# The causal mask added by products in the scores' own row tiles, in place of products with a 128x128 identity

## The chip, the cores and the metric

One NeuronCore of one Trainium2 chip runs the whole program. The metric is the device time of one execution in microseconds (us), lower is better; the number given for a kernel is the median of several runs.

## What is computed

The program chains a conditional FFN, an attention block with a mixture of experts, a LoRA layer and a second mixture. Only the attention is touched. For each of 32 batches of 256 tokens, with 16 heads of width 16 that share 4 key/value heads:

```python
attn = jnp.einsum('bqhd,bkhd->bhqk', q, k) * scale
causal = jnp.tril(jnp.ones((S, S), dtype=bool))
attn = jnp.where(causal, attn, jnp.float32(-jnp.inf))
attn = jax.nn.softmax(attn, axis=-1)
out = jnp.einsum('bhqk,bkhd->bqhd', attn, v).reshape(B, S, C)
```

The kernel gets the softmax's shift (the maximum of each row of masked scores) from one set of score products, and the exponentials from a second set with the keys on the partitions.

## The kernel before, in words

`attention_phase` is written out by hand, one pass of `body(i)` per batch on each engine, so the order of the code is the order of the engine's instructions. TensorE (PE) works on two batches in a pass: it makes the masked scores of batch i+1, in three rounds r = 0, 1, 2 (`scores`), and the turned scores, the weighted values and the projections of batches i, i-1 and i-2.

A round of `scores` has two parts. First come the score products (L1727), float32 with 16 rows of contraction. Each of the four key/value heads g has its operands on partitions 32g to 32g+15, so its products lie in row tile g of the PE array (32 rows by 128 columns), and its results go to a PSUM bank of its own, `slot(2r+1, g)` of the six banks of `ring`. Rounds 0 and 1 do the second 128 queries against 256 keys, two heads a bank; round 2 does the first 128 queries against 128 keys, four heads a bank. Then the mask is added to the last 128 keys of each head by one product a bank (L1731): stationary a bfloat16 identity `identb`, 128x128, moving `maskb`, which holds 0 or -1e30 for each query and key, once for each head. Four such products a round, each with an increment of `scores_done`.

VectorE (DVE) waits for `scores_done` and takes the negated maximum of each bank (L1248, `neg_max`, four a round), which increments `max_done`. PE waits for `max_done` in two kinds of places: before it turns the maxima (`turn_max`, L1777), and before it writes a bank of `ring` again, above all at the start of each `turned_scores` (L1747). The turned maxima go by ScalarE (ACT) or DVE and a DMA into the queries' tile (`shift_in`), which `turned_scores` also waits for.

After the mask products of a round, PE goes on with products that use the whole array: transposes of the normed rows (round 0, L1788 `normed`), of the attention's values (round 1, L1782), of the attention's output (round 2, L1788 `o`).

The constants come in the first phase, the conditional FFN: SyncE (SP) issues their 15 loads (`load_constants`, L196 to L198) between the loads of the FFN's first weights and activations, and ACT casts `identb` and `maskb` in the FFN's batches 20 and 21 (`weights_high`).

Of the kernel before, what the change touches and what calls it, by code (L numbers as in the profile page):

```python
# [14 lines left out]
P = 128  # L15
# [55 lines left out]

class AttentionConstants:

    LOADS = 15
    HIGHS = 5 + 4 * KT
    LOWS = 2 + 4 * KT

    def __init__(self, nc, ctx, sem):
        def sb(name, shape, dt=F32):
            return ctx.enter_context(nc.sbuf_tensor(name, shape, dt))  # L80

        self.ident = sb("at_ident", [P, P])
        self.identb = sb("at_identb", [P, P], BF16)
        self.mask = sb("at_mask", [P, P])
        self.one_rows = sb("one_rows", [P, 1])
        self.maskb = sb("maskb", [P, G, P], BF16)
        self.norm = sb("at_norm", [P, KT])
        self.norm_q = sb("at_norm_q", [P, KT])
        self.wqk_raw = sb("wqk_raw", [P, KT, QB + 1, P])
        self.wqk_hi = sb("wqk_hi", [P, KT, QB + 1, P], F32R)  # L90
        self.wqk_lo = sb("wqk_lo", [P, KT, QB + 1, P], F32R)
        self.wv_raw = sb("wv_raw", [P, KT, VW])
        self.wv = sb("wv", [P, KT, 2 * VW], F32R)
        self.wo_raw = sb("wo_raw", [P, KT, D])
        self.wo_hi = sb("wo_hi", [P, KT, D], F32R)
        self.wo_lo = sb("wo_lo", [P, KT, D], F32R)
        self.norm2 = sb("norm2", [P, KT])
        self.gate_raw = sb("gate_raw", [P, KT, EM])
        self.gate = sb("gate", [P, KT, 2 * EM], F32R)
        self.earlier_raw = sb("earlier_raw", [P, P])  # L100
        self.earlier = sb("earlier", [P, P], BF16)
        self.ones = sb("ones", [P, P], BF16)
        self.iota = sb("expert_iota", [P, EM])
        self.region = sb("region", [P, EM])
        self.rules = sb("rules", [P, RULES])
        self.tile_index = sb("tile_index", [1, 3 * TILES0])
        self.own_row = sb("own_row", [P, EM])
        self.const_in = sem("at_const_in")
        self.w_hi_done = sem("at_w_hi_done")
        self.w_lo_done = sem("at_w_lo_done")  # L110


def cond_ffn_phase(nc, sem, x_t, w_ug, w_dn, cond, c0, at, front, norm_w, w_qk, one_rows, w_v, w_o, ident_in, mask_in, route_consts):

    UG = 2 * KT * H0
    DN = HT0 * D
    with ExitStack() as ctx:
# [63 lines left out]
        @block.sync  # L181
        def _(sp):
            sp.dma_start(cond_sb[:], cond).then_inc(cond_in, 16)

            def load_x(j, par):
                i = 2 * j + par
                until(sp, x_hi_done, i - 1)
                alone(sp)
                until(sp, x_lo_done, i - 1)
                sp.dma_start(x_raw[par][:], x_t[bass.ds(i, 1)].rearrange("b p k s -> (b p) k s")).then_inc(x_in[par], 16)  # L190

            load_x(0, 0)
            sp.wait_ge(cond_max, 6)

            def load_constants():
                for dst, src in ((at.wqk_raw, w_qk), (at.one_rows, one_rows), (at.wv_raw, w_v), (at.wo_raw, w_o), (at.norm, norm_w), (at.ident, ident_in), (at.mask, mask_in),  # L196
                                 *zip((at.norm2, at.gate_raw, at.earlier_raw, at.iota, at.region, at.rules, at.tile_index, at.own_row), route_consts)):
                    sp.dma_start(dst[:], src).then_inc(at.const_in, 16)  # L198

            def picked(i):  # L200
                return sp.value_load(expert_row[0:1, bass.ds(i, 1)], min_val=0, max_val=E0 - 1)

            def load_up_gate(j, par):
                i = 2 * j + par
                e = picked(i)

                until(sp, ug_hi_done, 2 * i - 2)
                alone(sp)
                until(sp, ug_lo_done, i - 1)
                sp.dma_start(ug_raw[par][:], w_ug[bass.ds(e, 1)].rearrange("e p n -> (e p) n")).then_inc(ug_in[par], 16)  # L210

            def load_down(j, par):
                i = 2 * j + par
                e = picked(i)
                until(sp, dn_hi_done, 2 * i - 2)
                alone(sp)
                until(sp, dn_lo_done, i - 1)
                sp.dma_start(dn_raw[par][:], w_dn[bass.ds(e, 1)].rearrange("e p n -> (e p) n")).then_inc(dn_in[par], 16)

            load_up_gate(0, 0)  # L220
            load_x(0, 1)
            load_up_gate(0, 1)
            load_down(0, 0)
            load_constants()
            load_up_gate(1, 0)
            load_x(1, 0)
            load_down(0, 1)
            load_up_gate(1, 1)
            load_x(1, 1)
            load_down(1, 0)  # L230
            def load_pair(j):
                load_up_gate(j, 0)
                load_x(j, 0)
                load_down(j - 1, 1)
                load_up_gate(j, 1)
                load_x(j, 1)
                load_down(j, 0)

            with sp.Fori(2, PAIRS - WRITTEN_OUT) as j:
                load_pair(j)  # L240
            for b in range(Front.BATCHES):
                sp.wait_ge(c0_out[b], 16)
                front.load(sp, b)
            for j in range(PAIRS - WRITTEN_OUT, PAIRS):
                load_pair(j)
            load_down(PAIRS - 1, 1)
            sp.wait_ge(front.a_free, 1)
            front.move_odd_heads(sp, 0, front.q_t[0])
            sp.wait_ge(c0_done, B)
            sp.dma_start(c0[B - 1:B].rearrange("b p t d -> (b p) t d"), c0_sb[1][:]).then_inc(c0_last, 16)  # L250

        @block.scalar
        def _(act):
# [50 lines left out]
            def weights_high(n):  # L304
                if n == 0:
                    act.wait_ge(at.const_in, 16 * at.LOADS)
                    nc.scalar.activation(at.norm_q[:], at.norm[:], ACT.Copy, scale=HD ** -0.5).then_inc(at.w_hi_done, 1)
                    nc.scalar.activation(at.identb[:], at.ident[:], ACT.Copy).then_inc(at.w_hi_done, 1)
                elif n == 1:
                    nc.scalar.activation(at.maskb[:], at.mask[:].unsqueeze(1).broadcast_to([P, G, P]), ACT.Copy).then_inc(at.w_hi_done, 1)  # L310
                    nc.scalar.activation(at.earlier[:], at.earlier_raw[:], ACT.Copy).then_inc(at.w_hi_done, 1)
                elif n in (2, 4):
                    t = n // 2 - 1
                    act.wait_ge(at.w_hi_done, 1)
                    nc.scalar.activation(at.wqk_hi[:, t, 0:QB], at.wqk_raw[:, t, 0:QB], ACT.Copy, scale=at.norm_q[:, t:t + 1]).then_inc(at.w_hi_done, 1)
                    nc.scalar.activation(at.wqk_hi[:, t, QB], at.wqk_raw[:, t, QB], ACT.Copy, scale=at.norm[:, t:t + 1]).then_inc(at.w_hi_done, 1)
                elif n in (3, 5):
                    t = n // 2 - 1
                    nc.scalar.activation(at.wv[:, t, 0:VW], at.wv_raw[:, t], ACT.Copy, scale=at.norm[:, t:t + 1]).then_inc(at.w_hi_done, 1)
                    nc.scalar.activation(at.gate[:, t, 0:EM], at.gate_raw[:, t], ACT.Copy, scale=at.norm2[:, t:t + 1]).then_inc(at.w_hi_done, 1)  # L320
                elif n == 6:
                    nc.scalar.activation(at.wo_hi[:], at.wo_raw[:], ACT.Copy).then_inc(at.w_hi_done, 1)
# [396 lines left out]
def attention_phase(nc, sem, c0, at, front, x, sums, sorted_rows, results, routes, shared, we_source, later_weights, shared_sources, ended):  # L719

    with ExitStack() as ctx:
# [981 lines left out]
        def _(pe):  # L1703
# [4 lines left out]
            def scores(i, r):  # L1708
# [13 lines left out]
                for c, j in enumerate(heads_):  # L1722
                    for g in range(NKV):
                        rows = slice(32 * g, 32 * g + HD)
                        if r and c == 0 and g >= 2:
                            until(pe, exp_done, no_more_than(times(12, i, 4 * r + g - 1), 12 * B))
                        nc.tensor.matmul(slot(2 * r + 1, g)[:, c * keys:(c + 1) * keys], q_t[n][rows, j, q * P:(q + 1) * P], k_t[n][rows, 0:keys],  # L1727
                                         start=(c == 0), stop=False)
                for g in range(NKV):
                    out = slot(2 * r + 1, g)[:].rearrange("p (c s) -> p c s", s=keys)[:, :, q * P:(q + 1) * P]  # L1730
                    nc.tensor.matmul(out, at.identb[:], at.maskb[:, 0:len(heads_), :], start=False, stop=True).then_inc(scores_done, 1)  # L1731

            def turned_scores(i, r):

# [1408 lines left out]
def block_program(nc, t):  # L3143

    with ExitStack() as ctx:
# [22 lines left out]
        def passing_later_sem(name):  # L3168
# [2 lines left out]

        front_banks = ExitStack()
        front = Front(nc, ctx, front_banks, passing_later_sem, at, c0)
        cond_ffn_phase(nc, passing_sem, t["x_t"], t["w_ug"], t["w_dn"], t["cond"], c0, at, front, t["attn_norm_w"], t["w_qk"], t["one_rows"], t["w_v"], t["w_o"], t["ident"], t["causal"],
                       [t[n] for n in ("ffn_norm_w", "moe_gate_w", "earlier", "expert_iota", "region", "rules", "tile_index", "own_row")])
        routes = Routes(nc, ctx, moe_w_in)
        logits = ctx.enter_context(nc.sbuf_tensor("route_logits", [P, TT, B * E1], F32))
# [16 lines left out]
def lay_out(inputs):  # L3194
# [13 lines left out]
    def by_slice(b):  # L3208
# [32 lines left out]
        "expert_gu": np.concatenate([by_rows(a[F1 + "Wg"]), by_rows(a[F1 + "Wu"])], 2),  # L3241
        "expert_d": by_rows(a[F1 + "Wd"]),
        "ident": eye,
        "causal": np.where(later, MASKED, 0.0).astype(np.float32),
        "expert_iota": to_all(np.arange(EM, dtype=np.float32)),
        "earlier": later.astype(np.float32),
        "region": to_all(REGION * np.arange(EM, dtype=np.float32)),
# [22 lines left out]
```

## Time and profile before

| | |
|---|---|
| median of 3 runs | 2123.16 us (2119.22 to 2128.04) |
| span of the profiled execution | 2121.4 us |
| PE busy in it | 2043.6 us, 96% |
| DVE, ACT, POOL busy | 1352.5, 1116.8, 966.6 us |
| attention phase | about 297 to 955 us |
| FFN phase ahead of it | to about 295 us |

The profile is of one execution; its span lies 1.8 us under the median of the runs. Times in a timeline row are start and length of a stretch of like instructions, merged, in us from the span's start; brackets hold the idle time ahead of it and what ended it. "Busy" for PE is modelled and includes the time in which products overlap in the array, so the spacing of starts tells more than the length of one.

### The profile page before, as it was taken

Reading aid. Unit: us, or ns where it says so; the run is one execution under the profiler, and the core shown is the slowest. Engines: PE = TensorE matmul, PEld = TensorE weight load, DVE = VectorE, ACT = ScalarE, POOL = GpSimd, SP = SyncE. Lnnn points to the kernel's source line nnn. Section 1 sums busy time; section 2 is a strip of 40 time slices with the busy share of each in tenths; the row PEclk is TensorE's granted clock in tenths of the full one; section 3 lists DMA queues with packets and bytes.
Section 4 is the critical chain, followed back from the end, with each engine's and each line's share of the span. In section 5 each row is a group of like instructions: output and inputs, shape, how many; then the busy total and the mean of one; then the engine's idle time right before and its main releaser. Section 6 shows DMA issues by size and latency. Waiting matters only on the chain. (4 is left out here: it accounts for less than half of the span.)

```text
span 2121.4 us, 47931 instructions
## 1 busy us (share of the span) xinstructions
PE 2043.6 (96%) x16392; PEld 1739.7 (82%) x16392; DVE 1352.5 (64%) x2818; ACT 1116.8 (53%) x2219; POOL 966.6 (46%) x1062
## 2 busy tenths in 40 slices
PE   7999989999999999989979999999899999999997
PEld 7999975666666666659978999999888888888886
DVE  7888955667667667774636777788645454545452
ACT  6777745666666666655543333344344444444442
POOL 0000003356556556546634444444255656565653
PEclk9999998999999999989989999999999999999999
DMA  7667711123233233228964444544245454545442
GB/s 289 265 262 264 264 51 42 57 97 100 87 104 108 88 103 94 69 89 291 310 216 147 147 149 151 171 144 153 88 106 113 95 114 94 114 93 115 91 87 30
DMA packets 134528, 289.21 MB, mean 136 GB/s; under 512 B 23009, under 2 KB 64738, under 8 KB 128098
## 3 DMA queue, kind: packets, MB, share of 16 engines
q1 hardware_dynamic: 84322, 176.99, 24.9%
q0 software_dynamic: 50048, 110.14, 20.2%
q8 instruction: 96, 1.57, 0.3%
q14 instruction: 62, 0.51, 0.1%
HBM read 186.90 MB, written 95.42 MB: 133 GB/s over the span
## 5 line engine op out<-in xcount | busy, mean ns | idle before, releaser
L1248 DVE TENSOR_REDUCE neg_max<-ring 128x2 f32<-128x512 f32 (+1 forms) x384 | 250.4, 683 | 89.9 <-PE ring L1731 88.0
L1041 POOL TENSOR_SCALAR_AFFINE_SELECT weights_diag<-weights_diag 128x512 f32<-128x512 f32 x256 | 157.5, 640 | 266.4 <-ACT weights_diag L1139 266.4
L2903 POOL DMA_INDIRECT out<-q_t,row_put x128 | 201.7, 1576 | 158.8 <-ACT q_t L2967 132.4
L3041 DVE TENSOR_TENSOR ex_hid<-ex_up_ps,gelu 128x512 f32<-128x512 f32 x128 | 86.9, 688 | 173.2 <-ACT gelu L2951 160.9
L2951 ACT ACTIVATE gelu<-ex_gate_ps 128x512 f32<-128x512 f32 x128 | 76.1, 596 | 188.5 <-PE ex_up_ps L62 183.7
L2374 POOL DMA_INDIRECT picked_rows<-results,lo_row_now x128 | 134.5, 1051 | 56.0 <-issue 29.6
L1139 ACT ACTIVATE weights_diag<-ring 128x512 f32<-128x512 f32 x256 | 138.5, 600 | 20.4 <-PE ring L1747 14.5
L60 PE MATMUL ex_down_ps<-ex_dn_lo,ex_hid_hi 128*128 128x256 f32 x512 | 144.4, 282 | 2.8 <-issue 2.8
L61 PE MATMUL ex_down_ps<-ex_dn_hi,ex_hid_lo 128*128 128x256 f32 x512 | 144.4, 282 | 0.0
L62 PE MATMUL ex_down_ps<-ex_dn_hi,ex_hid_hi 128*128 128x256 f32 x512 | 144.3, 282 | 0.0
L1049 POOL DMA_INDIRECT sorted_rows<-h_sb,row_now x128 | 126.6, 989 | 35.0 <-issue 35.0
L360 POOL DMA_DIRECT2D c<-c_sb x31 | 17.1, 552 | 273.3 <-DVE c_sb L430 273.3
L1727 PE MATMUL ring<-k_t,q_t 16*128 16x128 f32 (+1 forms) x2048 | 120.5, 348 | 10.2 <-DVE neg_max L1248 5.2
L1139 ACT ACTIVATE weights_full<-ring 128x512 f32<-128x512 f32 x128 | 66.1, 604 | 105.2 <-PE ring L1747 66.9
L1747 PE MATMUL ring<-q_t,k_t 17*128 17x512 f32 x768 | 111.5, 651 | 2.9 <-DVE neg_max L1248 2.5
L1727 PEld LDWEIGHTS ring<-k_t,q_t 16*128 16x128 f32 x2048 | 86.9, 189 | 31.9 <-issue 23.4
L3034 DVE TENSOR_TENSOR ex_xt_lo<-ex_turned,ex_xt_hi 128x512 fp32r<-128x512 f32 x64 | 41.2, 686 | 106.5 <-ACT ex_xt_hi L2945 98.6
L2958 ACT ACTIVATE ex_hid_hi<-ex_hid 128x512 fp32r<-128x512 f32 x128 | 79.1, 628 | 41.7 <-DVE ex_hid L3041 37.9
L2421 ACT ACTIVATE ht_hi<-turned 128x512 fp32r<-128x512 f32 x32 | 19.1, 598 | 154.6 <-PE turned L2708 154.6
L60 PEld LDWEIGHTS ex_down_ps<-ex_dn_lo,ex_hid_hi 128*128 128x128 f32 x512 | 96.2, 188 | 4.6 <-issue 3.3
L61 PEld LDWEIGHTS ex_down_ps<-ex_dn_hi,ex_hid_lo 128*128 128x128 f32 x512 | 96.4, 188 | 1.4
L62 PEld LDWEIGHTS ex_down_ps<-ex_dn_hi,ex_hid_hi 128*128 128x128 f32 x512 | 96.6, 189 | 0.0
(404 smaller groups left out, 7513.8 us busy)
## 6 DMA issues: line engine op xcount, KB each, us to landing
ug_raw<-in_w_ug SPq DMA_DIRECT2D x32, 1028.0 KB, 5.0
dn_raw<-in_w_dn SPq DMA_DIRECT2D x32, 640.0 KB
q_t<-sorted_rows SPq DMA_DIRECT2D x136, 128.0 KB
moe_w<-in_expert_gu SPq DMA_DIRECT2D x16, 1024.0 KB
results<-c0n POOLq DMA_DIRECT2D x33, 256.0 KB
x_raw<-in_x_t SPq DMA_DIRECT2D x32, 256.0 KB, 5.0
c0n<-c SPq DMA_DIRECT2D x32, 256.0 KB, 4.7
c0r<-c SPq DMA_DIRECT2D x32, 256.0 KB
```

The costliest lines, as they stand in the source:

```text
L60: nc.tensor.matmul(out, lhs_hi, rhs_lo, start=start, stop=False)
L61: nc.tensor.matmul(out, lhs_lo, rhs_hi, start=False, stop=False)
L62: return nc.tensor.matmul(out, lhs_hi, rhs_hi, start=False, stop=stop)
L1041: nc.gpsimd.affine_select(part, part, [[0, G], [1, P]], ALU.is_ge, 0.0, base=0, channel_multiplier=-1).then_inc(kept_done, 1)
L1049: nc.gpsimd.indirect_dma_start(out=sorted_rows, out_offset=to, in_=h_sb[b[1] % 4][:, t, :], in_offset=None).then_inc(scattered[b[1] % 2], 16)
L1139: nc.scalar.activation(tile[:, g, :], slot(2 * r, g)[:], ACT.Exp).then_inc(exp_done, 1)
L1248: nc.vector.tensor_reduce(out, src, AX_X, ALU.max, negate=True).then_inc(max_done, 1)
L1727: nc.tensor.matmul(slot(2 * r + 1, g)[:, c * keys:(c + 1) * keys], q_t[n][rows, j, q * P:(q + 1) * P], k_t[n][rows, 0:keys], start=(c == 0 ...
L1747: nc.tensor.matmul(slot(2 * r, g)[:], k_t[n][rows, k * P:(k + 1) * P], q_t[n][rows, :, q * P:(q + 1) * P], start=True, stop=True).then_inc ...
L2374: nc.gpsimd.indirect_dma_start(out=picked[par][:, n, :], out_offset=None, in_=results, in_offset=bass.IndirectOffsetOnAxis(ap=row_now[par] ...
L2903: nc.gpsimd.indirect_dma_start(out=out_rows, out_offset=bass.IndirectOffsetOnAxis(ap=at, axis=0), in_=eo[c][:, n, :], in_offset=None, comp ...
L3041: nc.vector.tensor_tensor(hid[f % 2][:], up_ps[f % 2][:], gelu[f % 2][:], ALU.mult).then_inc(hid_done, 1)
```

## The change

The four products a round with the identity become sixteen, in the row tiles that the score products use. A new constant `placeb` holds, in each group of 32 partitions, four stationary matrices of 32 rows by 128 columns: number n puts row p of the group at query 32n + p. The mask constant is now the same 32-row pattern in each group: -1e30 where the column is above p. For each block n of 32 queries, and in it for each g, one product adds the pattern to the columns from 32n to the end, so the blocks have 128, 96, 64 and 32 columns a head. Block n of bank g runs in row tile g. Only the four products of the last block increment `scores_done`. `placeb` needs one load more, 128x512 float32, staged in a tile that is not in use yet, and its cast is over 512 columns instead of 128.

```diff
-    LOADS = 15
+    LOADS = 16
-        self.identb = sb("at_identb", [P, P], BF16)
+        self.placeb = sb("at_placeb", [P, NKV, P], BF16)
...
-(at.ident, ident_in), (at.mask, mask_in),
+(at.ident, ident_in), (at.mask, mask_in), (front.q_t[1][:, 0:2, :], place_in),
...
-nc.scalar.activation(at.identb[:], at.ident[:], ACT.Copy).then_inc(at.w_hi_done, 1)
+nc.scalar.activation(at.placeb[:].rearrange("p n c -> p (n c)"), front.q_t[1][:, 0:2, :].rearrange("p j s -> p (j s)"), ACT.Copy).then_inc(at.w_hi_done, 1)
...
-                for g in range(NKV):
-                    out = slot(2 * r + 1, g)[:].rearrange("p (c s) -> p c s", s=keys)[:, :, q * P:(q + 1) * P]
-                    nc.tensor.matmul(out, at.identb[:], at.maskb[:, 0:len(heads_), :], start=False, stop=True).then_inc(scores_done, 1)
+                for n in range(NKV):
+                    left_ = (NKV - n) * 32
+                    for g in range(NKV):
+                        rows = slice(32 * g, 32 * g + 32)
+                        out = slot(2 * r + 1, g)[:].rearrange("p (c s) -> p c s", s=keys)[:, :, q * P + 32 * n:(q + 1) * P]
+                        last = nc.tensor.matmul(out, at.placeb[rows, n, :], at.maskb[rows, 0:len(heads_), 0:left_], start=False, stop=(n == NKV - 1))
+                        if n == NKV - 1:
+                            last.then_inc(scores_done, 1)
...
-        "causal": np.where(later, MASKED, 0.0).astype(np.float32),
+        "causal": np.where(np.arange(P)[None, :] > np.arange(P)[:, None] % 32, MASKED, 0.0).astype(np.float32),
```

The first place is PE, rounds 2 and 0 of a pass in the middle of the attention, before (each row is one kind of product with its count; sizes are of the output):

```order
 L1727 MATMUL ring<-k_t,q_t 128x128 x16
 L1731 MATMUL ring<-maskb,at_identb 128x512 x4
 L1788 MATMUL piece_b<-at_ident,o 128x128 x4
 L1768 MATMUL piece_a<-weights_diag,v 32x512 x4
 L1747 MATMUL ring<-q_t,k_t 128x512 x4
```

The same place of the change, where lines behind L1731 have moved by three or five (L1793 is the old L1788, L1773 the old L1768, L1752 the old L1747):

```order
 L1727 MATMUL ring<-k_t,q_t 128x128 x16
 L1734 MATMUL ring<-maskb,at_placeb 128x512 x4
 L1734 MATMUL ring<-maskb,at_placeb 128x4x96 x4
 L1734 MATMUL ring<-maskb,at_placeb 128x4x64 x4
 L1734 MATMUL ring<-maskb,at_placeb 128x4x32 x4
 L1793 MATMUL piece_b<-at_ident,o 128x128 x4
 L1773 MATMUL piece_a<-weights_diag,v 32x512 x4
 L1752 MATMUL ring<-q_t,k_t 128x512 x4
```

Nothing else on PE moves; four products became sixteen ahead of the transposes, and the change from row tiles to the whole array now stands behind the mask products instead of ahead of them. Rounds 0 and 1 read the same with two heads (128x2x128 before; 128x2x128, 128x2x96, 128x2x64 and 128x2x32 now).

The second place is SP's queue in the FFN's first microseconds, where the loads of the constants stand; the difference reads:

```order
 L198 DMA at_ident<-in_ident 128x128
 L198 DMA at_mask<-in_causal 128x128
+L198 DMA q_t<-in_place 128x512
 L198 DMA norm<-in_ffn_norm_w 128x2
 L198 DMA gate_raw<-in_moe_gate_w 128x16
```

The load of 128x512 stands ahead of eight more constants and of the FFN's loads for its third batch; the rest of the queue keeps its order.

## Rows read from the trace of the kernel before

**Rows 1.** The page's first part: busy us, share of the span, instructions.

```profile
span 2121.4 us, 47931 instructions
PE 2043.6 (96%) x16392; PEld 1739.7 (82%) x16392; DVE 1352.5 (64%) x2818; ACT 1116.8 (53%) x2219; POOL 966.6 (46%) x1062
```

**Rows 2.** Busy us in a stretch (PE, PEld, DVE, ACT, POOL), then granted clock, DMA.

```profile
500.00:600.00 100.00, 100.00 (x987) 65.22 (x988) 69.35 (x192) 62.27 (x151) 56.43 (x73) 1.00 0.31 97
```

**Rows 3.** All waits of PE from 345 to 918 us: total, times, longest.

```profile
PE ring L1727 <- DMA q_t<-q_t: 0.3, 1, 0.3
PE ring L1727 <- issue: 0.2, 1, 0.2
```

**Rows 4.** Groups by line and shape, PE: busy us, mean ns, idle before.

```profile
L1731 PE MATMUL ring<-maskb,at_identb 128*128 128x256 bf16 x256 | 40.6, 283 | 0.0
L1731 PE MATMUL ring<-maskb,at_identb 128*128 128x512 bf16 x128 | 34.0, 389 | 0.0
L1788 PE MATMUL piece_b<-at_ident,o 128*128 128x128 f32 x128 | 19.7, 278 | 0.3 <-DVE logits L1341 0.3
L1836 PE MATMUL piece_b<-chosen,ones 128*128 128x8 bf16 x64 | 3.9, 166 | 0.0
```

**Rows 5.** Timeline of a round 0: start us, length us, engine, line.

```profile
619.66 1.15 PE L1727 MATMUL ring<-k_t,q_t 16*128 16x256 f32 x16
...
620.74 0.61 PE L1731 MATMUL ring<-maskb,at_identb 128*128 128x256 bf16 x4
621.06 1.29 DVE L1248 TENSOR_REDUCE neg_max<-ring 128x2 f32<-128x512 f32 x2 [0.32 <-PE ring L1731]
...
621.18 0.60 PE L1788 MATMUL piece_b<-at_ident,normed 128*128 128x128 f32 x4
```

**Rows 6.** Timeline, PE, the last row-tile step of that L1727 alone.

```profile
620.42 0.39 PE L1727 MATMUL ring<-k_t,q_t 16*128 16x256 f32 x3
```

**Rows 7.** Timeline of the round 2 ahead of it, up to the next turned scores.

```profile
613.36 1.17 PE L1727 MATMUL ring<-k_t,q_t 16*128 16x128 f32 x32
614.47 1.04 PE L1731 MATMUL ring<-maskb,at_identb 128*128 128x512 bf16 x4
614.90 1.29 DVE L1248 TENSOR_REDUCE neg_max<-ring 128x4 f32<-128x512 f32 x2 [1.97 <-PE ring L1731]
615.34 0.60 PE L1788 MATMUL piece_b<-at_ident,o 128*128 128x128 f32 x4
...
616.87 1.14 PE L1747 MATMUL ring<-q_t,k_t 17*128 17x512 f32 x8
```

**Rows 8.** Timeline, PE: from row tiles to transposes, without the mask between.

```profile
603.55 1.14 PE L1747 MATMUL ring<-q_t,k_t 17*128 17x512 f32 x8
604.62 0.66 PE L1788 MATMUL piece_b<-at_ident,h_sb 128*128 128x128 f32 x4
605.12 0.60 PE L1782 MATMUL piece_a<-at_ident,ot_sb 128*128 128x128 f32 x4
```

**Rows 9.** The lines' own views, L1747 and L1727: duration ns min/median/max, first, last start.

```profile
L1747 PE MATMUL ring<-q_t,k_t x768: 587/692/1218, 316.5 to 952.9; 17*128 17x512 f32 x192
...
L1727 PE MATMUL ring<-k_t,q_t x2048: 270/374/788, 298.7 to 936.5; 16*128 16x128 f32 x94, 16*128 16x256 f32 x93
```

**Rows 10.** Timeline, PE: small bfloat16 products on the whole array.

```profile
611.38 0.24 PE L1836 MATMUL piece_b<-chosen,ones 128*128 128x8 bf16 x4
```

**Rows 11.** Timeline, PE: two places at the attention's start that wait.

```profile
305.94 2.09 PE L1727 MATMUL ring<-k_t,q_t 16*128 16x256 f32 x16 [4.61 <-DVE neg_max L1248]
...
316.54 1.14 PE L1747 MATMUL ring<-q_t,k_t 17*128 17x512 f32 x8 [0.73 <-DVE neg_max L1248]
```

**Rows 12.** Timeline of the FFN's start: ACT and PE.

```profile
22.53 0.63 ACT L258 ACTIVATE x_hi<-x_raw 128x512 fp32r<-128x512 f32 x1 [1.27 <-DMA x_raw<-in_x_t]
...
28.65 0.39 PE L60 MATMUL ps_up<-x_lo,ug_hi 128*128 128x256 f32 x1 [0.22 <-DVE hid L412]
```

**Rows 13.** Busy us in a stretch of the FFN's start, columns as in rows 2.

```profile
20.00:53.00 33.00, 32.78 (x274) 32.58 (x273) 30.51 (x42) 26.55 (x48) 1.88 (x3) 1.00 0.81 303
```

More of the change, by code:

```diff
@@ L110, in __init__, with cond_ffn_phase @@
         self.w_lo_done = sem("at_w_lo_done")
-def cond_ffn_phase(nc, sem, x_t, w_ug, w_dn, cond, c0, at, front, norm_w, w_qk, one_rows, w_v, w_o, ident_in, mask_in, route_consts):
+def cond_ffn_phase(nc, sem, x_t, w_ug, w_dn, cond, c0, at, front, norm_w, w_qk, one_rows, w_v, w_o, ident_in, mask_in, place_in, route_consts):
     UG = 2 * KT * H0
@@ L195, in load_constants @@
             def load_constants():
-                for dst, src in ((at.wqk_raw, w_qk), (at.one_rows, one_rows), (at.wv_raw, w_v), (at.wo_raw, w_o), (at.norm, norm_w), (at.ident, ident_in), (at.mask, mask_in),
+                for dst, src in ((at.wqk_raw, w_qk), (at.one_rows, one_rows), (at.wv_raw, w_v), (at.wo_raw, w_o), (at.norm, norm_w), (at.ident, ident_in), (at.mask, mask_in), (front.q_t[1][:, 0:2, :], place_in),
                                  *zip((at.norm2, at.gate_raw, at.earlier_raw, at.iota, at.region, at.rules, at.tile_index, at.own_row), route_consts)):
@@ L3173, in block_program @@
         front = Front(nc, ctx, front_banks, passing_later_sem, at, c0)
-        cond_ffn_phase(nc, passing_sem, t["x_t"], t["w_ug"], t["w_dn"], t["cond"], c0, at, front, t["attn_norm_w"], t["w_qk"], t["one_rows"], t["w_v"], t["w_o"], t["ident"], t["causal"],
+        cond_ffn_phase(nc, passing_sem, t["x_t"], t["w_ug"], t["w_dn"], t["cond"], c0, at, front, t["attn_norm_w"], t["w_qk"], t["one_rows"], t["w_v"], t["w_o"], t["ident"], t["causal"], t["place"],
                        [t[n] for n in ("ffn_norm_w", "moe_gate_w", "earlier", "expert_iota", "region", "rules", "tile_index", "own_row")])
@@ L3243, in lay_out @@
         "ident": eye,
-        "causal": np.where(later, MASKED, 0.0).astype(np.float32),
+        "causal": np.where(np.arange(P)[None, :] > np.arange(P)[:, None] % 32, MASKED, 0.0).astype(np.float32),
+        "place": (np.arange(P)[:, None, None] % 32 + 32 * np.arange(NKV)[None, :, None] == np.arange(P)[None, None, :]).astype(np.float32).reshape(P, 2, S),
         "expert_iota": to_all(np.arange(EM, dtype=np.float32)),
```

## The prediction

> **What bounds the kernel now.** I read the page first: PE is busy 96% of the span, the others 64% or less [rows 1]. Then a stretch in the middle of the attention: there PE is busy 100.00 of 100 us at the full granted clock, while DVE has 30 us to spare, ACT and POOL about 38 and 44 [rows 2]. The list of waits says the same from the other side: from 345 to 918 us PE waits 0.5 us in all [rows 3]. So in this stretch a microsecond taken from PE's products is a microsecond of the kernel, unless a wait takes its place. The first passes wait for DVE's maxima [rows 11]; there the same saving is worth nothing.
>
> **What the mask costs now.** Spacing of starts is read from a merged row as (length - one product)/(count - 1). The 256-column mask products come every (0.61 - 0.28)/3 = 0.11 us [rows 4, 5], the 512-column ones every (1.04 - 0.39)/3 = 0.22 us [rows 4, 7]: 0.42 ns a column. The float32 transposes of 128 columns come every (0.60 - 0.28)/3 = 0.11 us as well [rows 4, 7], so float32 goes at 0.85 ns a column. Sixteen float32 score products of 256 columns would need 3.5 us at that rate one after the other; they take 1.08 [rows 5]. They run four abreast, one in each row tile, and three starts of a step lie within 0.02 us [rows 6].
>
> The last step of round 0 starts at 620.42 and streams 0.22 us, to 620.64; the mask starts at 620.74. The 0.10 between is the switch from row tiles to the whole array. With 4 x 0.11 for the masks the transposes begin at 621.18: 0.54 us from the last score column to the first transpose [rows 5]. Round 1 has the same products. In round 2 the last step starts at 614.53 - 0.27 = 614.26 (0.27 is the shortest product of that line), streams to 614.37, and the transposes begin at 615.34: 0.97 us [rows 7, 9].
>
> **What it will cost.** The new products need no switch behind the score products, since they lie in the same row tiles. If four run abreast at 0.42 ns a column, a round of two heads streams 256, 192, 128 and 64 columns: 0.11 + 0.08 + 0.05 + 0.03 = 0.27 us; four heads take 0.53. The switch now stands ahead of the transposes. The trace has that very pair: the last step of L1747 starts 0.59 us ahead of its end at 604.69, at 604.10, and streams 512 x 0.85 ns = 0.43, to 604.53 [rows 8, 9]; transposes then start at 604.62 and take 0.06 us longer than elsewhere (0.66 against 0.60). So 0.15 us. A round of two heads then costs 0.27 + 0.15 = 0.42 instead of 0.54, the round of four 0.53 + 0.15 = 0.68 instead of 0.97. Saved: 0.12 + 0.12 + 0.29 = 0.53 us a pass. Twenty-nine passes (1 to 29) make the scores of a next batch in the stretch that PE bounds: -15.4 us.
>
> No row shows bfloat16 in row tiles, so this has bounds. From the best end, what I took: nothing but streaming. From the worst, two. First, the steps of 64 columns may not be reached: small products with weights of their own come every (0.24 - 0.17)/3 = 0.025 us on the whole array [rows 4, 10]; if that held across row tiles, sixteen would take 0.40 us, rounds 0 and 1 would lose 0.01 each and round 2 would keep its 0.29, which is 0.27 a pass, -7.8 us. Second, four abreast may not go faster than the score products do, 0.85 ns a column: 0.53 + 0.15 = 0.68 and 1.07 + 0.15 = 1.22, a loss of 0.14, 0.14 and 0.25 a pass, +15.4 us. I take the best end, since [rows 6] is the nearest row: three products, each with weights of its own, start within 0.02 us there, which 0.025 each would not allow.
>
> The Trainium skill speaks against the change at this point: "TensorEngine Tiling (Array Packing)", section "Instruction Overhead", gives a fixed overhead of about 60 cycles for each product and advises against taking a tiling factor from a dimension that is already small, and "TensorE: Matmul & The Clock Gate" (section "Wait — 56ns, not 53.3ns?") gives a floor of about 25 ns between starts. By that rule the sum would be that of the first worst end, -7.8 us; the whole-array row agrees with it, the row-tile row does not.
>
> **What is late next.** DVE now begins its first maximum of round 2 0.43 us after the first mask, while the other three are still being made [rows 7]. Now all four banks end together: the last block of the first bank starts at 614.37 + 0.21 + 0.16 + 0.11 = 614.85 and ends about 0.22 later (0.05 of streaming on 0.17 for a product of almost no columns [rows 4]), so the maximum starts at 615.11 instead of 614.90. The pair that `turned_scores` waits for ends at 616.40 instead of 616.19. PE would be there at 616.58 instead of 616.87. A margin of 0.68 shrinks to 0.18: no wait yet. In round 0 the first maximum can start at 620.64 + 0.24 + 0.03 + 0.17 = 621.08, as now. The turned maxima's DMA loses 0.29 of the 3.5 us between L1727's round 2 and L1747 [rows 7]; PE's list of waits has no such wait in the middle [rows 3].
>
> In the first two passes PE waits for the maxima, 4.6 and 0.7 us at two of the places [rows 11], and each such chain starts with a mask: about 0.2 us later, some three times, less what the rounds that do not wait save. I put +0.5 (0 to 0.8).
>
> The load of 256 KB for `placeb` is not free. At the FFN's start ACT waits 1.27 us for the activations of the third batch, which are queued behind the constants, and the chain from there (the cast, the high parts behind it, DVE's low parts and hidden products) ends in a wait of PE, 0.22 us, after which PE is full [rows 12, 13]. At 303 GB/s the load takes 0.87 us of the queue [rows 13]: +0.9, between 0 (if the queue has room) and 1.4 (with the half microsecond that SP needs to issue it). The cast over 512 columns instead of 128 adds about 0.3 us to ACT once; ACT has 6 us free in 33 [rows 13], so nothing, and 0.3 if that cover were gone. 1152 products more in the instruction stream: nothing, by the idle 0.0 ahead of the groups in [rows 4].
>
> **Sum.** -15.4 + 0.5 + 0.9 = -14.0 us on the profiled span of 2121.4, 2107.4; the median of the runs stands 1.8 above that span, so 2109.2.
>
> **The rivals.**
> A, the forecast: 2109.2, 0.66% faster.
> B, short steps held up: sixteen starts at 0.025 us apart [rows 10], -7.8 + 1.4 = -6.4, 2116.8. For it: every row of small products on the whole array. Against: [rows 6]. If it is the weight load of each tile that lasts 0.11 us, a step of the float32 round 2, rounds 0 and 1 still save 0.03 each: 2114.5. (The Trainium skill's rule above gives B's price.)
> C, four abreast go no faster in bfloat16 than in float32, because the four banks take results at no more than 0.85 ns a column: +15.4 + 1.4 = +16.8, 2140. A pass saves 0.54 + 0.54 + 0.97 - 3 x 0.15 - 2560 columns; from 0.61 ns a column on that no longer pays the 1.4 us. For it: no row-tile row is faster than 0.85. Against: those rows are all float32, which has the same 0.85 on the whole array.
> D, a wait takes the saving back: if the maxima of round 2 begin 0.4 us later rather than 0.2, the margin of 0.18 is gone, and each further 0.1 costs 2.9 us; with the whole of round 2's 0.29 lost, -14.0 + 8.4 = -5.6, 2117.6; rounds 0 and 1 remain. For it: DVE idles 1.97 us for this mask [rows 7]. Against: the sum above.
> E, the start and the first passes cost twice what I put: 2110.6, inside A's spread.
>
> **How the numbers follow.** A 0.50, B 0.25, C 0.12, D 0.10, the rest 0.03. The runs before spread 0.4%, and about 0.5% (10.6 us) is what a measurement of this kernel can tell from no change. A lies on the faster side of that bound in eight cases of ten, B in one of ten, D in none: faster 0.43, same 0.44, slower 0.13. The range leaves out C and the far ends: 2103 (A with no price at the start, and the lower of the three runs) to 2122 (D at its worst with the ramp at its end). A's own range is 2105 to 2113.
>
> **What would show it.** Right: in the middle of the attention sixteen mask products in 0.27 to 0.30 us of starts in rounds 0 and 1, 0.48 to 0.55 in round 2, no mask later than 0.01 us behind the last score step's stream; transposes behind them at 0.66; passes 0.5 us shorter; PE's waits there still under 1 us. B would show blocks of 64 and 128 columns as far apart as those of 256; C would show steps of 0.22 and 0.16; D a wait of L1752 (the old L1747) for `neg_max` in the middle; the start's price shows in the FFN's third batch. What makes it wrong most easily is the rate of bfloat16 in four row tiles, which no row shows.

## The result and the profile after

| | before | changed |
|---|---|---|
| median of 8 runs each, side by side | 2124.46 us (2118.14 to 2128.23) | 2115.18 us (2111.37 to 2118.46) |
| ratio | | 0.9952, 95% interval 0.9938 to 0.9967 |
| span of the profiled execution | 2121.4 us | 2109.7 us |
| median, a second series | 2124.11 us (21 runs) | 2113.53 us (6 runs), ratio 0.9949, 0.9932 to 0.9966 |

The change makes the kernel 0.5% faster: 9.3 us by the first medians, 10.6 by the second. The forecast was 14.0.

The page's first part of the changed kernel, to be read beside [rows 1], and a stretch in the middle of the attention beside [rows 2] (columns as there):

```profile
span 2109.7 us, 50236 instructions
PE 2036.1 (97%) x17544; PEld 1752.2 (83%) x17544; DVE 1347.3 (64%) x2818; ACT 1117.4 (53%) x2219; POOL 963.0 (46%) x1062
...
500.00:600.00 100.00, 100.00 (x1185) 67.70 (x1185) 70.39 (x200) 64.26 (x154) 57.27 (x74) 1.00 0.31 99
```

PE runs 1152 products more and still has no free microsecond in the middle. A round 1, a round 2 and a round 0 on the timeline of the changed kernel, the last two to be read beside [rows 7] and [rows 5]:

```profile
605.66 1.32 PE L1727 MATMUL ring<-k_t,q_t 16*128 16x256 f32 x16
606.63 0.64 PE L1734 MATMUL ring<-maskb,at_placeb 32*128 32x256 bf16 x16
607.20 0.66 PE L1787 MATMUL piece_a<-at_ident,ot_sb 128*128 128x128 f32 x4
...
613.26 1.17 PE L1727 MATMUL ring<-k_t,q_t 16*128 16x128 f32 x32
614.26 0.72 PE L1734 MATMUL ring<-maskb,at_placeb 32*128 32x512 bf16 x16
614.91 0.66 PE L1793 MATMUL piece_b<-at_ident,o 128*128 128x128 f32 x4
615.00 1.29 DVE L1248 TENSOR_REDUCE neg_max<-ring 128x4 f32<-128x512 f32 x2 [2.18 <-PE ring L1734]
616.50 1.14 PE L1752 MATMUL ring<-q_t,k_t 17*128 17x512 f32 x8
...
619.28 1.15 PE L1727 MATMUL ring<-k_t,q_t 16*128 16x256 f32 x16
620.25 0.46 PE L1734 MATMUL ring<-maskb,at_placeb 32*128 32x256 bf16 x16
620.64 0.66 PE L1793 MATMUL piece_b<-at_ident,normed 128*128 128x128 f32 x4
```

From a round's first score product to the transposes it is 1.36 us in round 0, where it was 619.66 to 621.18, 1.52 [rows 5], and 1.65 in round 2, where it was 613.36 to 615.34, 1.98 [rows 7]. Round 1 takes 1.54 now (605.66 to 607.20). Before, it took 1.70:

```profile
605.65 1.33 PE L1727 MATMUL ring<-k_t,q_t 16*128 16x256 f32 x16
606.91 0.61 PE L1731 MATMUL ring<-maskb,at_identb 128*128 128x256 bf16 x4
607.35 0.60 PE L1782 MATMUL piece_a<-at_ident,ot_sb 128*128 128x128 f32 x4
```

The transposes behind each are 0.66 long instead of 0.60: the switch from row tiles to the whole array, which moved behind the masks, as in [rows 8]. So a round gives 0.10, 0.10 and 0.27 us, 0.47 by these rounded rows. The passes say the same more exactly. The starts of round 0 in the fourth pass and in the last one stand 28 passes apart, before and after:

```profile
360.84 0.93 PE L1727 MATMUL ring<-k_t,q_t 16*128 16x256 f32 x12 [0.29 <-DMA q_t<-q_t]
...
918.93 0.93 PE L1727 MATMUL ring<-k_t,q_t 16*128 16x256 f32 x12 [0.24 <-issue]
```

```profile
366.98 0.88 PE L1727 MATMUL ring<-k_t,q_t 16*128 16x256 f32 x9 [0.82 <-ACT weights_diag L1139]
...
911.06 1.10 PE L1727 MATMUL ring<-k_t,q_t 16*128 16x256 f32 x13 [0.25 <-issue]
```

558.09 us became 544.08: 0.50 us a pass, 14.0 in all. But look at where the rows begin. The first scores of the attention start at 298.66 before and 298.58 after:

```profile
298.66 1.15 PE L1727 MATMUL ring<-k_t,q_t 16*128 16x256 f32 x16 [1.82 <-PEq L117]
```

```profile
298.58 1.84 PE L1727 MATMUL ring<-k_t,q_t 16*128 16x256 f32 x16 [1.81 <-PEq L117]
```

The fourth pass starts 62.2 us later before and 68.4 us later after. The first three passes, the ramp, lost 6.2 us in this pair of profiles. (The spans differ by 11.7 us and not by 14.0 - 6.2 = 7.8: the rest, from the start of the last pass to the end, was 1202.5 us before and 1198.6 after. The profiles of this document have 1197 to 1203 there, whatever the masks, so I put none of it down to the change.) The windows over the ramp, before and then after, show with what:

```profile
298.00:352.00 54.00, 44.01 (x356) 28.54 (x356) 25.48 (x54) 20.20 (x46) 12.71 (x24) 0.78 0.13 41
```

```profile
298.00:352.00 54.00, 45.64 (x388) 31.29 (x388) 22.12 (x45) 18.07 (x42) 10.06 (x20) 0.59 0.13 41
...
330.00:340.00 10.00, 10.00 (x60) 7.71 (x61) 3.36 (x7) 2.87 (x7) 0.15 (x1) 0.50 0.01 2
```

The column before the DMA share is the granted clock, a mean over its two levels, 2.4 GHz (1.00) and 1.2 GHz (0.50). At 0.78, PE was at half clock for 0.44 x 54 = 24 us of the stretch; at 0.59, for 44. From 330 to 340 us PE of the changed kernel is busy without a break and at half clock throughout.

### The profile page after: what moved, and what is told of

The parts are those of the page before. It is cut to its first block and busy times, and to the rows that moved or that the text cites. A ratio compares the mean times of both kernels' runs of the same rounds, so it can differ in the third digit from the quotient of the medians.

```text
span 2109.7 us, 50236 instructions
## 1 busy us (share of the span) xinstructions
PE 2036.1 (97%) x17544; PEld 1752.2 (83%) x17544; DVE 1347.3 (64%) x2818; ACT 1117.4 (53%) x2219; POOL 963.0 (46%) x1062
## 5 line engine op out<-in xcount | busy, mean ns | idle before, releaser
L1727 PE MATMUL ring<-k_t,q_t 16*128 16x128 f32 (+1 forms) x2048 | 124.0, 356 | 9.1 <-DVE neg_max L1248 4.3
L1752 PE MATMUL ring<-q_t,k_t 17*128 17x512 f32 x768 | 112.7, 657 | 3.7 <-DVE neg_max L1248 3.3
L1727 PEld LDWEIGHTS ring<-k_t,q_t 16*128 16x128 f32 x2048 | 89.4, 194 | 31.3 <-issue 23.7
```

The costliest lines, as they stand in the source:

```text
L1752: nc.tensor.matmul(slot(2 * r, g)[:], k_t[n][rows, k * P:(k + 1) * P], q_t[n][rows, :, q * P:(q + 1) * P], start=True, stop=True).then_inc ...
```

## The experiments

The trace leaves three theories of the ramp. **M**: the form of the mask products in the first three passes keeps TensorE at half clock longer. **L**: the new load shifts the attention's start, and with it the clock. **C**: the ramp's clock is chance from one execution to the next, and the pair of profiles tells nothing. Each kernel was timed beside the kernel before, whose median in the three series was 2124.11, 2124.13 and 2124.83 us. "Mean clock" is the granted clock over a whole execution, which every run lists; the profiles are of one execution each.

Seven kernels hold both forms of the mask and choose by pass i or round r; the ramp is i = -1, 0, 1. This is the edit of the first three; the later four keep the old mask for one head only and repeat it in the product, `at.causalb[:].unsqueeze(1).broadcast_to([P, len(heads_), P])`:

```diff
+                if not tiled(i[1], r):
+                    for g in range(NKV):
+                        out = slot(2 * r + 1, g)[:].rearrange("p (c s) -> p c s", s=keys)[:, :, q * P:(q + 1) * P]
+                        nc.tensor.matmul(out, at.identb, at.causalb[:, 0:len(heads_), :], start=False, stop=True).then_inc(scores_done, 1)
+                    return
                 for n in range(NKV):
```

**load_only**: tiled() is False.

> All masks stay products with the 128x128 identity; of the change only the 256 KB load and its cast remain (with eight small ScalarE copies late in the FFN that set the identity and the old mask). Theory M (the mask products' form keeps TensorE at 1.2 GHz longer in the first three passes): the ramp, from the first scores to the first scores of the fourth pass, stays at 62 us with about 24 us of half clock, and the time is that of the kernel before, 2124 (2122 to 2127). Theory L (the load shifts the start of the attention and with it the clock): ramp 66 to 69 us, 2129 to 2131. My prediction's startup price of 0.9 us would show in the time of the first scores, 299.6 instead of 298.7; the traces so far say 298.6.

2127.89 us (2127.40 to 2131.14), ratio 1.0018 (1.0007 to 1.0029). The first scores came at 301.58, so the eight ScalarE copies that set the identity and the old mask cost some 3 us of their own; that spoils the size, and the kernel was run again in another form below. The time lies between what M and L gave, and the ramp was 67.0 us, 34 us of it at half clock, which is L's length and not the 62 of M.

**ramp_identity**: tiled() is i >= 2, with the same helper copies.

> Identity masks in the passes -1, 0 and 1, row tiles from pass 2 on. Theory M: ramp 62 us with about 24 us of half clock, the 28 passes after it 0.50 us shorter each, so 2110 (2108 to 2112), 5 us faster than the changed kernel. Theory C (the ramp's clock is chance of a run) and theory L: ramp 66 to 69 us, 2115, the time of the changed kernel.

2115.72 us (2112.76 to 2118.23), no better than the changed kernel, where M gave 2110; its first scores came at 303.6, 5 us late, with the same copies, and its ramp was 67.8 us, not 62. As it stands, it tells nothing against C.

**ramp_tiled**: tiled() is i < 2, with the same helper copies.

> Row tiles in the passes -1, 0 and 1 alone, identity masks from pass 2 on. Theory M: ramp 68 us with about 44 us of half clock, 2130 (2128 to 2133), 6 us slower than the kernel before. Theory C: ramp 62 us, 2124. Passes after the ramp as long as before (19.82 and 20.02 us).

2132.95 us (2130.09 to 2135.07), ratio 1.0039 (1.0025 to 1.0052): 5.1 us slower than load_only, from which it differs in the masks of the three passes of the ramp alone. Its nine executions have mean clocks of 0.973 to 0.975 over the whole span, load_only's eleven 0.976 to 0.979: no overlap. The windows over the ramp, load_only and then ramp_tiled:

```profile
298.00:352.00 54.00, 43.22 (x301) 28.56 (x306) 21.05 (x43) 17.56 (x41) 9.62 (x19) 0.68 0.13 40
```

```profile
298.00:352.00 54.00, 43.13 (x356) 30.30 (x360) 19.58 (x40) 15.70 (x37) 8.19 (x17) 0.60 0.10 31
```

That speaks for M. But load_only, with identity masks, is at 0.68 here and not at the 0.78 of the kernel before. And of the 7.1 us between these two profiles only 3.8 lie in the ramp (70.8 us against 67.0): the first scores of ramp_tiled came 1.3 us later, at 302.90, and 2.0 lie behind the start of the last pass.

**after_again**: the changed kernel unchanged.

> The changed kernel once more, beside the others on one chip. Theories M and L: again a ramp of 67 to 70 us with 40 us or more of half clock, 2115. Theory C: some executions of it have a ramp of 62 us, so that the mean clock of its runs reaches 0.981 in some and 0.972 in others.

2113.53 us (2111.78 to 2117.08), ramp 69.9 us at 0.59. All fourteen executions of the changed kernel have mean clocks of 0.972 to 0.976; none reaches the 0.981 that C asked for.

For the second and third series GpSimd sets the identity and the old mask, at 212 to 240 us, in the FFN, where it is idle most of the time; the mask's load goes to the unused tile that `placeb` is staged in:

```diff
+                if is_at(j, par, 22):
+                    pool.wait_ge(at.const_in, 16 * at.LOADS)
+                    nc.gpsimd.tensor_copy(at.identb[:], at.ident[:]).then_inc(at.masks_done, 1)
...
+                        nc.gpsimd.tensor_copy(at.causalb[rows, 32 * n:P], front.q_t[1][rows, 2, 0:P - 32 * n]).then_inc(at.masks_done, 1)
```

**load_alone**: tiled() is False.

> load_only once more, with the identity and the old mask set by GpSimd early in the FFN instead of by ScalarE late in it, since those ScalarE copies put the first scores 2.9 us later (301.6 instead of 298.7). If that delay was all of the 3.8 us that load_only lost: first scores at 298.5 to 299.5, time 2124 to 2125, mean clock as that of the kernel before. If the load itself costs (my 0.9): 2125. Theory L (the load lengthens the ramp): 2128.

2125.79 us (2119.35 to 2129.51), ratio 0.9998 (0.9986 to 1.0011). The load costs nothing that this can tell (the interval leaves 2.3 us at most), and L with its 5 us falls. Two of its twelve executions have mean clocks of 0.981 and 0.982, which are as high as any of the kernel before; the one profiled has 0.978 and a ramp of 67.0 us. On the timeline of load_alone, ACT's wait for the third batch's activations, which was 1.27 us [rows 12], and the first scores:

```profile
22.37 0.63 ACT L260 ACTIVATE x_hi<-x_raw 128x512 fp32r<-128x512 f32 x1 [2.02 <-DMA x_raw<-in_x_t]
...
298.63 1.15 PE L1744 MATMUL ring<-k_t,q_t 16*128 16x256 f32 x16 [1.93 <-PEq L119]
```

The wait is 0.75 us longer, and the scores start where they did.

**identity_ramp**: tiled() is i >= 2.

> Identity masks in passes -1 to 1, row tiles after, with the masks set by GpSimd. Theory M with the size that the first four runs suggest once the late start is taken off (3.7 us between the two forms in the ramp): first scores at 298.7, ramp 62 to 67 us with 24 to 34 us of half clock, time 2110 to 2111, 4 us under the changed kernel. Theory C: 2114 to 2115, no better than the changed kernel.

2110.79 us (2107.29 to 2111.27), ratio 0.9926 (0.9910 to 0.9943). All five executions lie under all fourteen of the changed kernel, and the median lies 4.4 and 2.7 us under its two medians. That is the number M gave; but the kernels were timed in different series, and the intervals of the ratios just overlap. Its mean clocks are 0.976 to 0.979. The windows over the ramp, and the fourth pass:

```profile
298.00:352.00 54.00, 44.15 (x304) 27.22 (x304) 22.12 (x45) 18.16 (x42) 10.05 (x20) 0.68 0.14 41
...
367.64 0.71 PE L1744 MATMUL ring<-k_t,q_t 16*128 16x256 f32 x8 [1.24 <-DMA q_t<-q_t]
```

The clock is higher than in the changed kernel, 0.68 against 0.59, as M says. The ramp is no shorter: 68.9 us from the first scores at 298.78, against 68.4 and 69.9 in the two profiles of the changed kernel, and over the 62 to 67 expected.

**before_again**: the kernel before, one profile.

> The kernel before, unchanged, for a second profile of its ramp. Theory M: 62 to 67 us with 24 to 34 us at half clock; if it shows 40 us or more, identity masks do not keep the clock up, and the difference between the two profiles of the result was chance.

2118.80 us; ramp 61.8 us, at 0.78. So two profiles of this kernel show a short ramp, where four with the load and identity masks show 67.0 to 68.9 us. Both executions, though, have a mean clock of 0.981, and of 62 further executions of it only four have 0.981 or more; their median is 0.978, which is load_alone's, whose ramp was 67.0 us. So C seems half right: by the mean clocks, the profile that I forecast from had a shorter ramp than most. No profile of a more usual execution of this kernel was taken to show it.

**ramp_filler**: the changed kernel with 15 filler products, which lie on the whole array and compute nothing of use, nine in pass -1 and twice three in pass 0:

```diff
+            def fill(i, count):
+                take_a("q", i)
+                for _ in range(count):
+                    nc.tensor.matmul(piece_a[:], at.placeb[:, 0, :], at.maskb[:], start=True, stop=True)
...
+                if i[1] == 0:
+                    fill(i, 3)
                 if has:
                     turned_scores(i, 0)
...
+                if i[1] == 0:
+                    fill(i, 3)
                 if has_scores:
                     scores(i, 0)
...
+                if i[1] == -1:
+                    fill(i, 9)
                 if has_scores:
                     scores(i, 1)
```

> The changed kernel with 15 products more (128x128 weights, 512 columns, into a bank that holds nothing yet): 9 ahead of the wait for neg_max in pass -1, 3 ahead of turned_scores and 3 ahead of the scores of pass 0. They compute nothing that is used. If TensorE's half clock in the ramp comes from its idle time there: half clock in the ramp falls from 44 us to 25 or less, the ramp from 68 to 70 us to 62 to 65, time 2109 to 2112. If idle time is not what sets it, or DVE's chain sets the ramp whatever the clock: 2114 to 2117 (up to 2 us more for products that reach past the waits).

2111.51 us (2110.01 to 2114.33), ratio 0.9931 (0.9916 to 0.9947), mean clock 0.978 in all five. The time is as expected; the ramp of the profile is 66.9 us, 34 us of it at half clock: less than in the changed kernel, and more than the 62 to 65 and 25 expected.

**ramp_filler_rows**: the same, but in one row tile:

```diff
-                    nc.tensor.matmul(piece_a[:], at.placeb[:, 0, :], at.maskb[:], start=True, stop=True)
+                    nc.tensor.matmul(piece_a[:], at.placeb[0:32, 0, :], at.maskb[0:32], start=True, stop=True)
```

> ramp_filler with the same 15 products in the same places, as wide and as many, but each in one row tile (32 rows) and not on the whole array. If what counts is that TensorE is not idle: as ramp_filler, mean clock 0.978, half clock in the ramp 34 us, 2110 to 2113. If products in a quarter of the rows do not hold the clock as whole-array ones do: as the changed kernel, mean clock 0.972 to 0.976, 44 us, 2113 to 2116.

2114.35 us (2110.56 to 2118.81), ratio 0.9943 (0.9924 to 0.9962), mean clocks 0.972 to 0.978, median 0.975. The times overlap with both. The windows of the two profiles don't, but this one is of the slowest of the eight executions, at 0.972; three others, at 0.977 and 0.978 and 2110.6 to 2111.0 us, are as fast as ramp_filler. ramp_filler first, with two stretches of it, then ramp_filler_rows with the same:

```profile
298.00:352.00 54.00, 46.85 (x406) 29.86 (x407) 22.07 (x45) 18.40 (x43) 10.35 (x20) 0.68 0.13 41
299.50:305.00 5.50, 2.94 (x33) 1.54 (x25) 2.38 (x4) 1.50 (x5) 0.05 (x2) 1.00 0.33 98
...
320.00:325.00 5.00, 3.39 (x48) 2.00 (x47) 3.19 (x6) 3.43 (x10) 2.37 (x4) 1.00 0.22 56
```

```profile
298.00:352.00 54.00, 51.41 (x378) 33.45 (x379) 19.49 (x41) 16.96 (x40) 9.62 (x19) 0.51 0.13 38
299.50:305.00 5.50, 5.50 (x33) 2.40 (x25) 2.40 (x4) 1.50 (x5) 0.05 (x2) 0.50 0.39 95
...
320.00:325.00 5.00, 5.00 (x45) 2.84 (x38) 0.38 (x2) 2.96 (x8) 2.46 (x4) 0.50 0.17 54
```

The kernel whose PE is busier is the one at half clock: 5.50 of 5.50 us at 0.50, against 2.94 of 5.50 at 1.00. Both stretches hold 33 products, and the nine fillers among them take 4.01 us in place of 2.11, so the longer busy time is in part the half clock's own doing. But in this execution a TensorE without a break did not get the full clock back.

**identity_ramp_filler**: identity_ramp with ramp_filler's products.

> identity_ramp with the 15 whole-array products of ramp_filler. If both bring the clock up in different places: half clock in the ramp under 30 us, 2107 to 2109. If both do the same thing, or the maxima set the ramp: 2110 to 2112, as either alone.

2107.33 us (2102.54 to 2113.03), ratio 0.9911 (0.9887 to 0.9936), mean clocks 0.978 to 0.984: the fastest of all, and the one whose median clock, 0.981, lies clearly above that of before. Its profile, of its slowest execution, shows 0.72 over the ramp, which is 65.5 us long. The interval overlaps with that of identity_ramp alone, so that the two add up is likely but not shown.

Two runs size the masks themselves. **round2_tiled**: tiled() is r == 2.

> Row tiles in round 2 of every pass, identity masks in rounds 0 and 1. In the trace of the changed kernel the stretch from a round's first score product to the product behind its masks is 0.33 us shorter in round 2 and 0.17 us shorter in rounds 0 and 1, and the transposes behind each are 0.06 us longer. If those add up: passes 0.27 us shorter than before, -7.6 us over 28 passes, 2117 to 2119. If only the three together give what was measured (one wait that all three relieve): less than 0.2 us a pass, 2120 or more.

2119.96 us (2111.97 to 2124.41), ratio 0.9975 (0.9959 to 0.9991). Its fourth and its last pass:

```profile
367.21 1.15 PE L1744 MATMUL ring<-k_t,q_t 16*128 16x256 f32 x16
...
917.74 0.92 PE L1744 MATMUL ring<-k_t,q_t 16*128 16x256 f32 x11 [0.24 <-issue]
```

550.53 us over 28 passes, 7.56 under before: 0.27 us a pass, as expected, so the rounds add up. The total is 4.9 us under before, 2.7 less than that, and its mean clock (median 0.975) is that of the changed kernel, as is its ramp, 68.6 us, 44 us of it at half clock: by these, the masks of round 2 alone are enough to bring the half clock.

**wide_blocks**: the changed kernel with every block 128 queries wide; `maskb` now holds 96 columns of zeros ahead of the 32-row pattern, and each block takes its 128 columns from there. The products' part of the edit:

```diff
-                    left_ = (NKV - n) * 32
+                    seen = at.maskb[:, 96 - 32 * n:96 - 32 * n + P].unsqueeze(1).broadcast_to([P, len(heads_), P])
...
-                        last = nc.tensor.matmul(out, at.placeb[rows, n, :], at.maskb[rows, 0:len(heads_), 0:left_], start=False, stop=(n == NKV - 1))
+                        last = nc.tensor.matmul(out, at.placeb[rows, n, :], seen[rows], start=False, stop=(n == NKV - 1))
```

> The changed kernel with every block 128 queries wide (zeros where a block's columns were left out): 384 columns more per round of two heads and bank, 768 more in round 2. If columns set the price, 0.42 ns each and four abreast: 0.16 + 0.16 + 0.32 = 0.64 us a pass, +18 us, 2131 to 2134, steps 0.11 us (round 2: 0.22) apart. If each product's own price set it (rival B: short steps held up), the blocks of 64 and 128 columns cost as much already, and it is under 0.4 us a pass, 2126 or less.

2134.01 us (2126.37 to 2139.61), ratio 1.0045 (1.0029 to 1.0061). Its fourth and its last pass:

```profile
364.13 1.15 PE L1728 MATMUL ring<-k_t,q_t 16*128 16x256 f32 x16
...
926.29 0.93 PE L1728 MATMUL ring<-k_t,q_t 16*128 16x256 f32 x12 [0.24 <-issue]
```

562.16 us, 18.1 over the changed kernel: 0.65 us a pass for 1536 columns a row tile, 0.42 ns a column. Columns set the price, down to the blocks of 64.

This run also bears on the ramp. Its masks lie in row tiles in every pass, and yet:

```profile
298.00:352.00 54.00, 43.55 (x420) 28.18 (x421) 22.79 (x47) 20.17 (x46) 11.60 (x23) 0.72 0.15 41
```

The ramp is 65.5 us long, 30 us of it at half clock, less than in any profile of identity masks with the load and without the filler products. It is the fastest of the eleven executions, at a mean clock of 0.980; the others have 0.972 to 0.979, and the median of all is 0.975. Row tiles, then, do not by themselves bring the half clock in every execution.

## Why the prediction was right, and where it was off

The time, 2115.18 us, lies in the range, 6 us over the forecast of 2109.2 and 2 over A's own 2105 to 2113. By the number alone rival B would do better, with its 2116.8 and 2114.5. The rows decide: what A says of the masks is what happened, and one term of its sum, the first passes, was too small.

**The masks: right.** Four views of the timeline of one round 0, each cut a step later, show the blocks one after the other:

```profile
620.25 0.29 PE L1734 MATMUL ring<-maskb,at_placeb 32*128 32x256 bf16 x4
620.25 0.37 PE L1734 MATMUL ring<-maskb,at_placeb 32*128 32x256 bf16 x8
620.25 0.43 PE L1734 MATMUL ring<-maskb,at_placeb 32*128 32x256 bf16 x12
620.25 0.46 PE L1734 MATMUL ring<-maskb,at_placeb 32*128 32x256 bf16 x16
```

With the groups' means for a product of 256 columns (0.280 us) and of 64 (0.193), the last of the sixteen starts 0.46 - 0.19 = 0.27 us after the first; I had named 0.27 to 0.30. In round 2 it is 0.72 - 0.22 = 0.50, in 0.48 to 0.55. The switch behind them is in the transposes, 0.66. Rivals B (0.025 us a product: 0.40 for sixteen) and C (a first step of 0.22) are out, by these rows and by wide_blocks. The Trainium skill's floor of about 25 ns between starts ("TensorE: Matmul & The Clock Gate", section "Wait — 56ns, not 53.3ns?") does not hold across row tiles in this trace: sixteen products with weights of their own start in 0.27 us, 18 ns apart.

**The sum over the passes: 1.4 us too large.** I took 0.53 us for 29 passes, -15.4. It is 0.50, and 28 of them are steady: -14.0. By the rounded rows round 2 gave 0.27 where I had 0.29, rounds 0 and 1 0.10 each where I had 0.12.

**What is late next: right.** DVE's first maximum of round 2 starts at 615.00, 1.74 us behind the round's first score product, where it was 1.54 [rows 7]: 0.20 later, forecast 0.21. Two of them end at 616.29, and L1752 goes at 616.50: a margin of 0.21, forecast 0.18. In the list of waits between the ramp and the last pass of the changed kernel only one line is left, and it is no wait for a maximum. Rival D did not come:

```profile
PE ring L1727 <- issue: 0.5, 2, 0.2
```

**The load: 0.9 was too much.** ACT waits longer in the FFN's third batch, 0.3 us in the changed kernel and 0.75 in load_alone (the wait itself differs between executions: 0.62 us in before_again, 2.26 in after_again), but the first scores start at 298.58 and 298.63, against 298.66. before_again has them at 298.13, the kernels with the load at 298.5 to 298.8, so up to 0.5 us may be real; load_alone's ratio of 0.9998 cannot tell so little.

**The ramp: the term that was mis-sized.** The step was "I put +0.5 (0 to 0.8)", worked out from the waits for the maxima alone [rows 11]. Such a wait did grow: L1752 of pass 0 waits 1.37 us for `neg_max` where L1747 waited 0.73, as all four banks of round 2 now end together.

```profile
318.37 1.16 PE L1752 MATMUL ring<-q_t,k_t 17*128 17x512 f32 x8 [1.37 <-DVE neg_max L1248]
```

That is the 0.73 of every profile with identity masks in round 2 and the 1.36 or 1.37 of every one with row tiles there, where no filler products stand. The size that I put would have covered it. What the sum had no term for is the clock: I took durations at full clock and never read the granted clock over the first passes. From the first scores to the fourth pass, before and then in the changed kernel:

```profile
298.66:360.84 62.18, 52.56 (x436) 33.54 (x437) 30.26 (x59) 26.75 (x63) 13.92 (x26) 0.81 0.12 37
```

```profile
298.58:366.98 68.40, 59.80 (x545) 41.06 (x545) 30.66 (x60) 27.36 (x64) 13.95 (x26) 0.68 0.11 34
```

PE idles 9.6 us and then 8.6, so the waits in sum did not grow; its busy time did, by 7.2 us.

With the form of the mask in the ramp as the only difference, the price is 5.1 us (ramp_tiled against load_only, timed together) and 2.7 to 4.4 (the changed kernel against identity_ramp). The second pair uses the very times that are to be explained; by the first, -14.0 + 5.1 is -8.9, or -10.2 if the later start of ramp_tiled (1.3 us) is not the masks' doing; -9.3 and -10.6 were measured. Rival E named the place with far too small a price. The 6.2 us between the two first profiles overstates it, if the one before had a shorter ramp than most.

That the masks of the three passes make the difference is shown by exchanging them alone, in times and mean clocks: the mean clocks of ramp_tiled and load_only do not overlap, those of the changed kernel and identity_ramp (0.972 to 0.976, 0.976 to 0.979) only at the edge. That the clock is the way by which they do it is less sure. These are the ramps of the profiles, with the time at half clock worked out from the granted clock over each (2 x (1 - clock) x length):

| masks in the ramp | ramp, us | at half clock, us |
|---|---|---|
| identity, no load (before, before_again) | 62.2, 61.8 | 24, 24 |
| identity (load_only, load_alone, ramp_identity, identity_ramp) | 67.0, 67.0, 67.8, 68.9 | 34, 34, 31, 34 |
| row tiles (changed, after_again, ramp_tiled) | 68.4, 69.9, 70.8 | 44, 45, 48 |
| row tiles, whole-array filler products (ramp_filler) | 66.9 | 34 |
| row tiles, blocks of 128 (wide_blocks) | 65.5 | 30 |

With the load, the changed kernel's row tiles go with 10 us or more of additional half clock, and ramp_filler brings the half clock and the ramp back without touching the masks. But the ramps of the third line are only some 2 us longer on average than those of the second, and they overlap; how much of the 2.7 to 5.1 us is the clock is open. So is what in the sixteen products does it: wide_blocks has them in row tiles too, and its one profile is no worse than those with identity masks. ramp_filler and ramp_filler_rows, which differ in the rows that the fillers use, have one profile each, and the second is of that kernel's slowest execution. When the clock falls and rises differs between executions of one kernel besides, and that stays unexplained.

## What to carry to other kernels

Products of few rows that follow a row-tiled step can cost no more than the time of their columns (0.42 ns each here, four tiles at once), if they go into the row tiles that are in use already; the price of the switch to the whole array is then paid once, by whatever follows. Size a saving from the stretch that the engine bounds, and read the granted clock in the stretches where it waits: here a change of form cost 2.7 to 5.1 us in three passes, more than the 1.5 us that it could have saved there, and the clock fell with it. Where a term rests on such a stretch, one profile is not enough; compare the times and mean clocks of many executions first.

## What the hardware showed that I had not expected

TensorE can be busy without a break and stay at half clock. In ramp_filler_rows it was busy 51.41 of 54 us at 0.51 of its clock. In the changed kernel it stayed at 0.50 from 330 to 340 us with 10.00 of 10 us busy, and the masks' form is not needed for that: identity_ramp shows the same over the same 10 us, with identity masks.

```profile
330.00:340.00 10.00, 10.00 (x65) 6.26 (x69) 3.43 (x8) 3.45 (x8) 0.00 (x0) 0.50 0.05 10
```

The Trainium skill ("TensorE: Matmul & The Clock Gate", section "Part 1: The HAM clock gate (the "warmup" mystery)") says that the half clock is the default and that activity releases it; with PE's busy time taken as the activity, these rows do not agree. In ramp_filler, nine filler products on the whole array, 2.11 us of them, sat in a stretch that kept 1.00 with PE busy 2.94 of 5.50 us.

Products in four different row tiles start within 0.01 to 0.02 us of one another, by the rounded rows (a row of four is 0.29 us long, one product 0.280), sixteen of them in 0.27 us. And bfloat16 streams there at the 0.42 ns a column that it has on the whole array, in all four at once.
